# Graph attention on one core: float16 pairs, two projections in one phase, one exponential per weight, chunks of five tiles

**Profiler page.** How to read it: one execution, slowest core, us unless ns; L and a number is a source line. 1 busy time by engine, 2 the same in 40 slices (tenths; PEclk the granted TensorE clock), 3 DMA queues, 4 the chain that set the end, 5 groups by cost and what they waited for, 6 DMA issues and landing times. The chain is left out here.

```text
span 5039.0 us, 80358 instructions
## 1 busy us (share of the span) xinstructions
PE 4213.8 (84%) x30415; PEld 3114.4 (62%) x30415; DVE 2414.0 (48%) x4456; ACT 1277.2 (25%) x2773; POOL 516.8 (10%) x724
## 2 busy tenths in 40 slices
PE   4775399999999399999999797888568828879998
PEld 4775255555555255555555686787458717767777
DVE  7664533333333433333333445539842472347774
ACT  2332211111111111111111221138611421117773
POOL 4663000000000000000000000000100030012220
PEclk9887599999999699999999899889789967989999
DMA  1334411111110211111110111414332231422312
GB/s 40 83 88 127 136 46 53 53 51 52 51 51 22 79 46 54 54 51 53 50 51 22 51 38 57 147 63 139 115 107 71 65 109 59 135 63 65 85 44 85
DMA packets 339375, 354.10 MB, mean 70 GB/s; under 512 B 165717, under 2 KB 287767, under 8 KB 338882
## 3 DMA queue, kind: packets, MB, share of 16 engines
q1 hardware_dynamic: 206478, 262.20, 17.9%
q0 software_dynamic: 10528, 52.71, 3.2%
q10 hardware_dynamic: 122004, 34.01, 3.0%
HBM read 271.30 MB, written 77.41 MB: 69 GB/s over the span
## 5 line engine op out<-in xcount | busy, mean ns | idle before, releaser
L819 PE MATMUL rgcn_sums<-rgcn_counts,x_part 128*128 128x512 f16 (+1 forms) x5760 | 1022.3, 339 | 6.1 <-issue 6.1
L819 PEld LDWEIGHTS rgcn_sums<-rgcn_counts,x_part 128*128 128x128 f16 x5760 | 560.9, 98 | 459.3 <-issue 8.4
L791 PE MATMUL rgcn_prod<-rgcn_w_hi,rgcn_m_hi 128*128 128x384 f16 x2160 | 707.1, 327 | 22.8 <-issue 14.3
L791 PE MATMUL rgcn_prod<-rgcn_w_lo,rgcn_m_hi 128*128 128x384 f16 x2160 | 707.0, 327 | 0.0
L791 PE MATMUL rgcn_prod<-rgcn_w_hi,rgcn_m_lo 128*128 128x384 f16 x2160 | 707.0, 327 | 0.0
L849 ACT ACTIVATE rgcn_m_hi<-rgcn_mean 128x512 f16<-128x512 f32 (+1 forms) x324 | 172.7, 551 | 1774.0 <-DVE rgcn_mean L883 1632.6
L894 DVE SCALAR_TENSOR_TENSOR rows<-rgcn_prod,rgcn_unscale,rows 128x384 f32<-128x384 f32 x360 | 221.9, 617 | 576.7 <-PE rgcn_prod L791 576.7
L883 DVE TENSOR_TENSOR rgcn_mean<-rgcn_sums,rgcn_inv 128x512 f32<-128x512 f32 (+1 forms) x288 | 161.0, 586 | 672.1 <-PE rgcn_sums L819 662.1
L204 PE MATMUL adj_acc<-adj_hot_column,adj_hot_source 128*128 128x144 f16 x4000 | 305.3, 237 | 99.4 <-ACT adj_count L360 77.3
L204 PEld LDWEIGHTS adj_acc<-adj_hot_column,adj_hot_source 128*128 128x128 f16 x4000 | 287.6, 104 | 102.9 <-issue 92.1
L791 PEld LDWEIGHTS rgcn_prod<-rgcn_w_hi,rgcn_m_hi 128*128 128x128 f16 x2160 | 212.1, 98 | 165.7 <-issue 17.0
(11 more groups left out here) (381 smaller groups left out, 7923.4 us busy)
## 6 DMA issues: line engine op xcount, KB each, us to landing
rgcn_counts<-edge_counts SPq DMA_DIRECT2D x320, 128.0 KB, 2.1
rgcn_w_raw<-L_gnn_W POOLq DMA_DIRECT2D x16, 2304.0 KB, 9.6
edge_counts<-adj_stage ACTq DMA_DIRECT2D x80, 320.0 KB
agg_counts<-all_counts SPq DMA_DIRECT2D x80, 256.0 KB, 2.6
res_none<-no_edge SPq DMA_DIRECT2D x20, 640.0 KB, 4.5
agg_counts<-all_counts SPq DMA_DIRECT2D x90, 128.0 KB, 2.1
experts_raw<-L_ffn_W SPq DMA_DIRECT2D x8, 1152.0 KB, 5.7
rgcn_counts<-edge_counts SPq DMA_DIRECT2D x160, 56.5 KB, 1.8
```

Source lines behind the costliest of these rows:

```text
L791: last = pe.matmul(prod[h][:, 0:HD], a[k][:, f, at], b[w_k][:, f, half(h)], start=f == 0 and b is w_hi and a is m_hi, stop=f == KB - 1 and ...
L819: last = pe.matmul(sums[f][:, 0:width(c)], part[:, s, f * P:(f + 1) * P], counts[:, s % CS, 0:width(c)], start=s == 0 and part is x_hi, st ...
```

**Timings so far.**

| what | value |
|---|---|
| time, median of 3 runs | 5046.93 us (5043.26 to 5049.72) |
| the profiled execution | 5040.68 us, span 5039.0 us |
| first product of the residual of layer 1; last of the main projection | 3177.4; 3366.0 us |
| aggregation 1, window 3450 to 3500 us: busy | TensorE 40.4, VectorE 46.5, ScalarE 43.2, GpSimd 0 of 50 us |
| first product of the residual of layer 2; last of the main projection | 3735.8; 3926.0 us |
| aggregation 2, its products | 3942.6 to 4050.6 us |
| aggregation 2, window 4000 to 4050 us: busy | TensorE 50.0, VectorE 26.7, ScalarE 24.0, GpSimd 0 of 50 us |

**Task.**

```python
def gat_conv(x, edge_index, W, a_src, a_dst, bias, heads, out_ch, concat):
    ...
    xl = (x @ W).reshape(n, heads, out_ch)
    alpha_src = jnp.einsum('nhc,hc->nh', xl, a_src)
    alpha_dst = jnp.einsum('nhc,hc->nh', xl, a_dst)
    e = jax.nn.leaky_relu(alpha_src[src] + alpha_dst[dst], 0.2)
    m = jax.ops.segment_max(e, dst, num_segments=n)
    e = jnp.exp(e - m[dst])
    s = jax.ops.segment_sum(e, dst, num_segments=n)
    alpha = e / (s[dst] + 1e-16)
    msg = xl[src] * alpha[:, :, None]
    out = jax.ops.segment_sum(msg, dst, num_segments=n)
    ...
h0 = x
h = gat_conv(x, edge_index, W1, a_src1, a_dst1, b1, HEADS, HID, True)
h = layer_norm(h, g1, be1)
h = jax.nn.relu(h)
h = h + (h0 @ Wr1 + br1)
h1 = h
h = gat_conv(h, edge_index, W2, a_src2, a_dst2, b2, 1, OUT_DIM, False)
h = layer_norm(h, g2, be2)
h = h + (h1 @ Wr2 + br2)
```

**Patch.** All operands of the graph attention's matmuls become float16 pairs, scaled by powers of two, in place of float32r pairs. The residual and the main projection of a layer share one phase with four jobs of 512 (layer 1) or 384 columns (layer 2) in place of eight and six of 256; a job's scale comes from the largest weight, which is reduced over partitions by a store and a broadcast load. The columns of ones are written in that phase. The aggregation forms the maximum of the two logits first (on VectorE) and takes one exponential; its steps are 128 sources by 640 destinations in both layers; GpSimd makes the low part. In layer 2 the weights of all 20 steps stay in memory, and TensorE goes through them one destination tile after the other. The scales of the logits' weights and of the second layer's features are found by some small operations of VectorE in the phases that make them (the latter from a bound on the layer norm's output).

```diff
+def project_pair_phase(nc, name, f_hi, f_lo, f_unscale, kbs, jobs, most_dram, beside=None, ones=None):
...
+                        for kb in range(kbs):
+                            for a, b in ((0, 0), (0, 1), (1, 0)):
+                                last = pe.matmul(prod[i % 4][:, 0:w], f[a][:, kb, t * P:(t + 1) * P],
+                                                 w_parts[b][j % 2][:, kb, 0:w], start=kb == 0 and (a, b) == (0, 0),
+                                                 stop=kb == kbs - 1 and a == 1)
...
+                def send_most(j):
+                    act.wait_ge(most_made, j + 1)
+                    act.dma_start(most_dram[j % 2].rearrange("(p o) -> p o", o=1), most[:, j % 2:j % 2 + 1])\
+                        .then_inc(most_out[j % 2], 16)
+
+                def fetch_most(j):
+                    act.wait_ge(most_out[j % 2], (j // 2 + 1) * 16)
+                    act.dma_start(most_row[:, j % 2, :], most_dram[j % 2].partition_broadcast(P))\
+                        .then_inc(most_in[j % 2], 16)
+
+                def weight(j):
+                    act.wait_ge(small, (j + 1) * SMALL)
...
+                    act.activation(w_hi[j % 2][:, :, 0:w], raw[j % 2][:, :, 0:w], ACT.Copy,
+                                   scale=scale[:, j % 2:j % 2 + 1]).then_inc(w_hi_s, 1)
...
+                def find_most(j):
+                    v.wait_ge(raw_in[j % 2], (j // 2 + 1) * 16)
...
+                    v.tensor_reduce(most[:, j % 2:j % 2 + 1], raw[j % 2][:, :, 0:jobs[j][1]], mybir.AxisListType.XY, ALU.max,
+                                    apply_absolute_value=True).then_inc(most_made, 1)
...
 def aggregate_phase(...):
...
+        CT, CW = 5, 5 * P
...
-        chunks = CHUNKS if B == 1 else [(t, 2) for t in range(0, NT, 2)]
...
+        WHOLE = B > 1
+        RING = G * S if WHOLE else 4
...
-                    act.activation(e1[:, n % 2, 0:nt * P], shift[:, h % 2, 0, at], ACT.Exp, bias=cols[:, s, h:h + 1])
-                    act.activation(e2[:, n % 2, 0:nt * P], shift[:, h % 2, 1, at], ACT.Exp,
-                                   bias=source_fifth[:, s, h:h + 1]).then_inc(e_made, 1)
+                    act.activation(e[:, n % 2, :], larger[:, n % 2, :], ACT.Exp, bias=source_more[:, 0, s, h:h + 1])\
+                        .then_inc(e_made, 1)
...
+            @block.gpsimd
+            def _(pool):
+                for n in range(len(steps)):
+                    pool.wait_ge(hi_s, n + 1)
+                    pool.tensor_tensor(p_lo[:, n % RING, :], weight[:, n % 4, :], p_hi[:, n % RING, :], ALU.subtract)\
+                        .then_inc(lo_s, 1)
...
-                def second_part(n):
-                    nt = steps[n][3]
-                    v.wait_ge(hi_s, n + 1)
-                    v.tensor_tensor(p_lo[n % 4][:, 0:nt * P], weight[:, n % 3, 0:nt * P],
-                                    p_hi[n % 4][:, 0:nt * P].bitcast(F32), ALU.subtract).then_inc(lo_s, 1)
...
+                    v.scalar_tensor_tensor(out=larger[:, n % 2, :], in0=shift[:, h % 2, 0, at],
+                                           scalar=source_more[:, 1, s, h:h + 1], in1=shift[:, h % 2, 1, at],
+                                           op0=ALU.add, op1=ALU.max).then_inc(larger_s, 1)
...
+                    v.scalar_tensor_tensor(out=weight[:, n % 4, :], in0=e[:, n % 2, :], scalar=1.0,
+                                           in1=counts[:, n % 4, :], op0=ALU.min, op1=ALU.mult).then_inc(weight_s, 1)
...
+                if WHOLE:
+                    for g in range(G):
+                        for k in range(CT):
+                            room(g, k)
+                            for s in range(S):
+                                if k == 0:
+                                    pe.wait_ge(lo_s, g * S + s + 1)
+                                last = product(g * S + s, g, k, s)
+                            last.then_inc(used, 1)
...
 def gat_layers(...):
...
-        project_phase(nc, "res1", f_hi, f_lo, KB, [
...
-        project_phase(nc, "xl1", f_hi, f_lo, KB, [
...
-        ones_phase(nc, "ones1", xl_hi, xl_lo, [j * (c1 + 2) + c1 for j in range(heads)])
...
+        project_pair_phase(nc, "proj1", f_hi, f_lo, n_unscale, KB, jobs, most,
+                           beside=lambda ph: Maxima(ph, heads, ident, cols, src_rows, no_edge_dram, shifts),
+                           ones=(xl_hi, xl_lo, [h * (c1 + 2) + c1 for h in range(heads)]))
```

More of the change, by code:

```diff
@@ L1 @@
+import math
 from contextlib import ExitStack, contextmanager
@@ L523, in _, with norm_phase @@
                 v.reciprocal(inverse[:, :], least[:, :]).then_inc(made, 1)
-def norm_phase(nc, name, x, ident, tokens=None, features=None, keep=None, load=None,
+def norm_phase(nc, name, x, ident, tokens=None, features=None, f_scale=None, keep=None, load=None,
                after=None):
@@ L651 @@
 X_SCALE = 2.0 ** 10
+XL1_FACTOR, XL2_FACTOR = 2.0 ** -20, 2.0 ** -25
 def power_below(v, sem, at, top, power, scale):
@@ L1334, in __init__ @@
         self.wa_row = ph.sb("wa_row", [n, rest])
-        self.wa_hi, self.wa_lo = ph.sb("wa_hi", [P, kbs, P], F32R), ph.sb("wa_lo", [P, kbs, P], F32R)
+        self.top, self.power, self.scale, self.unscale = (ph.sb(x, [n, 1]) for x in (
+            "wa_top", "wa_power", "wa_scale", "wa_unscale"))
+        self.wa_hi, self.wa_lo = ph.sb("wa_hi", [P, kbs, P], F16), ph.sb("wa_lo", [P, kbs, P], F16)
         self.blank = ph.sb("blank", [P, kbs, P])
-        self.row = ph.sb("row", [P, NP])
+        self.row = ph.sb("row", [n, NP])
         self.acc = ph.ps("logit_acc", [P, 3, 512])
@@ L1402, in vector_end @@
     def vector_end(self, v):
-        n = 2 * self.heads
+        n, halves = 2 * self.heads, self.halves()
         v.wait_ge(self.wa_made, 1)
-        for b, (c0, c1) in enumerate(self.halves()):
-            v.tensor_copy(self.wa_row[:, c0:c1], self.acc[0:n, b, 0:c1 - c0]).then_inc(self.wa_taken, 1)
+        v.tensor_reduce(self.top[:, :], self.acc[0:n, 0:2, 0:halves[0][1]], mybir.AxisListType.XY, ALU.max,
+                        apply_absolute_value=True).then_inc(self.small, 1)
+        v.wait_ge(self.small, 1)
+        power_below(v, self.small, 1, self.top[:, :], self.power[:, :], self.scale[:, :])
+        v.tensor_scalar(self.unscale[:, :], self.power[:, :], self.f_unscale[0:n, 0:1], 1.0 / F16_TOP, ALU.mult,
+                        ALU.mult).then_inc(self.small, 1)
+        for b, (c0, c1) in enumerate(halves):
+            v.tensor_scalar(self.wa_row[:, c0:c1], self.acc[0:n, b, 0:c1 - c0], self.scale[:, 0:1], None, ALU.mult)\
+                .then_inc(self.wa_taken, 1)
         v.wait_ge(self.wa_turned, 1)
@@ L1636, in _, with turn_pair_phase, ready, where @@
                     side.vector_end(v)
+def turn_pair_phase(nc, name, rows, blocks, ident, f_hi, f_lo, scale, after=None):
+    with Phase(nc, name) as ph:
+        turned_s, hi_made, lo_made = (ph.sem(x) for x in ("turned", "hi_made", "lo_made"))
+        steps = [(t, f, min(4, blocks - f)) for t in range(NT) for f in range(0, blocks, 4)]
+        def ready(engine):
+            engine.wait_ge(lo_made, len(steps))
+        follower = after(ph, ready) if after else None
+        turned = [ph.ps(f"turned{k}", [P, 4, P]) for k in range(4)]
+        def where(t, f, n):
+            return slice(None), slice(f, f + n), slice(t * P, (t + 1) * P)
+        with nc.Block() as block:
+            @block.sync
+            def _(sp):
+                if follower:
+                    follower.sync_begin(sp)
+                    follower.sync_end(sp)
+            @block.tensor
+            def _(pe):
+                for i, (t, f, n) in enumerate(steps):
+                    if i >= 4:
+                        pe.wait_ge(lo_made, i - 3)
+                    for k in range(n):
+                        last = pe.transpose(turned[i % 4][:, k, :], rows[:, t, (f + k) * P:(f + k + 1) * P],
+                                            ident[:, :])
+                    last.then_inc(turned_s, 1)
+                if follower:
+                    follower.tensor(pe)
+            @block.scalar
+            def _(act):
+                for i, (t, f, n) in enumerate(steps):
+                    act.wait_ge(turned_s, i + 1)
+                    act.activation(f_hi[where(t, f, n)], turned[i % 4][:, 0:n, :], ACT.Copy, scale=scale[:, 0:1])\
+                        .then_inc(hi_made, 1)
+                if follower:
+                    follower.scalar(act)
+            @block.vector
+            def _(v):
+                if follower:
+                    follower.vector_begin(v)
+                for i, (t, f, n) in enumerate(steps):
+                    v.wait_ge(hi_made, i + 1)
+                    v.scalar_tensor_tensor(out=f_lo[where(t, f, n)], in0=turned[i % 4][:, 0:n, :], scalar=scale[:, 0:1],
+                                           in1=f_hi[where(t, f, n)], op0=ALU.mult, op1=ALU.subtract).then_inc(lo_made, 1)
+                if follower:
+                    follower.vector_end(v)
```

(134 more changed lines are left out.)

321 lines of the change are left out of this document (234 added, 87 removed).

**Outcome.** Change in run time: +0.19%.

| kernel | median | span |
|---|---|---|
| before | 5048.41 us (5043.26 to 5051.04, 20 runs) | 5039.0 us |
| after the change | 5058.23 us (5055.39 to 5061.76, 20 runs) | 5056.4 us |

The ratio after to before is 1.0019, 95% interval 1.0013 to 1.0026: slower by 9.8 us. The profiled executions differ by 17.4 us, of which that of before accounts for much: at 5040.68 us it lies 7.7 us under its median. The first and the last line of the next table are phases that the change all but leaves alone, and 6.2 us of the 17.4 lie there.

The account below looks back on a forecast made before the run. Aggregation 1 was taken as bound by VectorE, aggregation 2 by TensorE. Terms +30 (aggregation 1), +12 (aggregation 2), -12 (projections), +8 (logits, bound), minus about 10, gave +28 us: 5075 us, range 4990 to 5110.

Parts of the forecast that it names:

- The direction and the mechanism: Whole kernel: slower by 28 us (chance 0.55), as VectorE and GpSimd passes side by side run nearly one after the other.
- the 0.2%: Whole kernel: the band around the time before, given chance 0.12, against 0.33 for faster and 0.55 for slower.
- the first aggregation: Aggregation 1, bound by VectorE: 80 steps of 3.2 us, 255 us in all against 221, counted as 30 us lost.
- passes that miss each other: Deduction from the summed terms, about 10 us, for VectorE and GpSimd passes that do not run side by side.
- The 0.92: Aggregation step: factor on VectorE's 1.64 us plus GpSimd's 1.5 us, for passes that run nearly one after the other.
- the eviction: Aggregation 1, VectorE: 0.3 us per step, added in full on top of the two engines' passes.
- the forecast's other side: Aggregation 1: GpSimd's float16 output takes less of what is shared; about 165 us, kernel about 4985 us; no separate chance.
- The projections: Both projections: about 10 us of products, the 12 us break and phase of ones saved, about 20 us added; 6 won each.
- the phase of ones: Projections: a separate phase that goes away, counted among the savings without a size of its own.
- The second aggregation: Aggregation 2, bound by TensorE: ten first steps at the slower rate with TensorE nearly empty, about 12 us lost.
- the logits and the bound: Work for the logits and the bound: adds 8 us in all.

**Why the prediction was wrong in size.**

The kernel became 9.8 us slower (ratio 1.0019, interval 1.0013 to 1.0026); 28 us were forecast. The direction and the mechanism held, though the measured 0.19% lies just inside the 0.2% to which the forecast gave a chance of 0.12. One term carried most of the error: the first aggregation, put at 30 us longer, less about 10 us for passes that miss each other, measured 0.3 us shorter.

**Main cause of the outcome: the savings of the change are given back at the places where they arise.** The products of the projections are 63 us shorter (36 us by the float16 products, 27 us by the break between the two halves, which is gone), and the search for the largest weight ahead of them costs 44.6 us (with a constant in its place the kernel took 5013.66 us). The aggregation lost a VectorE pass per step, and GpSimd, to which it went, slows the two that are left from 0.82-0.88 to 2.02 us while it runs. With the low part back on VectorE the kernel took 5038.71 us, 20 us less than the changed kernel and 0.18% less than the one before: moving the low part is what turns the change from a small gain into a small loss.

**The first aggregation was forecast 30 us longer and came out equal (221.4 and 221.1 us). This is the step that failed.** The forecast took 0.92 of the sum of the passes when alone (2 x 0.82 us on VectorE, 1.5 us on GpSimd), 2.89 us, and then added 0.3 us per step for the eviction (VectorE's passes that divide the finished sums): 3.2 us. The measured mean is 221.1 / 80 = 2.76 us. Both parts were too long.

The passes: two steps without an eviction between them take 5.42 us in the trace after the change, 2.71 us each. The 0.92 held, but the times alone were shorter. Without GpSimd beside them VectorE's two passes make a step of 1.53 us, since each starts before the record of the last one ends, and GpSimd's shortest pass takes 1.39 us: 0.92 x (1.53 + 1.39) = 2.69 us. Over 80 steps this is about 14 us.

The eviction: its five passes read the accumulators and one tile, and take 0.48 us each with or without GpSimd beside them. Meanwhile GpSimd finishes what it has, and the two steps that follow run at 1.53 us each. So in ten steps an eviction takes about 3.4 us and the two faster steps give back 2.4 us: it adds 0.1 us a step, not 0.3, which is 16 us over 80 steps. The 10 us for passes that miss each other covered only a part of that. Even so not all of the eviction is free of GpSimd: its small operation over 5 columns took 0.88 to 0.95 us beside a GpSimd pass and 0.23 us without.

The Trainium skill, SBUF — State Buffer, section "Who interferes with whom", says that a VectorE instruction with two inputs in SBUF contends with a GpSimd instruction that reads SBUF, and that one with at most one such input, outside the 2-port modes, does not. Both halves agree with this trace: 2.02 against 0.82 to 0.88 us for the passes over two tiles, 0.48 us either way for the eviction's passes over the accumulators and one tile.

**That VectorE and GpSimd slow each other was shown, not only argued.** With GpSimd's pass cut to 16 columns, all else equal, VectorE's passes were all at 0.82 to 0.88 us, the first aggregation fell from 221 to 154 us, and the kernel to 4982.54 us. The wait goes both ways: that short GpSimd pass took 0.76 us beside VectorE's passes over two tiles and 0.21 us beside an eviction. Had the two engines been independent, as the forecast's other side had it (about 165 us for the first aggregation), the change would have been clearly faster.

**The projections were forecast 6 us shorter each; they won about 4 and 8 us, in part by luck.** The forecast set 10 us of shorter products, 12 us of break and the phase of ones against about 20 us ahead of the first product. Measured, the products alone won 18 us per layer and the break 12.5 and 14.3 us. The way to the first product grew by 28 us per layer; without the scaling of the logits' weights, which the forecast counted elsewhere, by 27 and 24 us. So the gain and the cost were both put too low, and the errors cancel. That the phase of ones is gone does not show: the first product of each aggregation came 2.8 and 5.4 us later after the last one of the projection.

Most of the way is the search, 22 us: 3.4 us of the maximum, 17.1 us in which VectorE waits for a store of 128 values and their broadcast, and the small steps of the scale. The rest can be read from the two traces, layer 1 and layer 2: 2.1 and 0.9 us by the larger load, 3.0 and 2.2 us by the larger split, 0.8 and 3.5 us by the logits; these were not tried one by one. Of the wait 5 us were a queue behind other loads: with those loads issued later the wait fell to 12.1 us and the kernel to 5047.34 us. The rest is the two transfers' own time: in that run the store took 7.3 us and the broadcast 4.9 us while nothing else was moved.

**The second aggregation was forecast 12 us longer, the logits and the bound 8 us.** The second aggregation's products take 4.6 us more and begin 5.4 us later after the last projection: 10 us, near the forecast. The layer norm with the bound takes 5.8 us more, 3.3 of them one reduction over 3072 columns; with the logits' 0.8 and 3.5 us this makes 10 us.

**The strongest other side of the forecast** was that GpSimd's float16 output would leave VectorE free. It did not: VectorE's passes stretched from 0.82 to 2.02 us, much as in the layer norm of the kernel before (0.91 to 2.51 us). GpSimd's inputs are still a float32 and a float16 tile; that this is the reason was not tried.

**What to carry to other kernels.**

Before a pass over two tiles is moved from VectorE to GpSimd, look in the trace for a place where both run such passes at once, and add the two times where they overlap; here the move cost 20 us although it took one of VectorE's three passes away. While VectorE's passes read the accumulators, GpSimd's passes run undisturbed, so that time should not be added in full on top. A scale that has to go through memory and back costs its full latency ahead of the first product (22 us per layer here), and the shorter products mostly pay for it. Finding it in an earlier phase, beside other work, is the way out that these runs suggest; it was not tried, nor was the constant scale together with the low part on VectorE.

**What the runs showed of the hardware that was not expected.**

- A store of 128 single values from 128 partitions took 11.7 us to land beside large loads and 7.3 us without them; the transfers of 256 KB in the same phase landed in 2.4 us at the median.
- A VectorE pass that waits for nothing starts about 0.08 us before the last one's record ends: two passes recorded at 0.88 and 0.82 us make a step of 1.53 us, and three at 0.82 to 0.88 us one of 2.37 us. Sums of recorded lengths overstate an engine that never waits.
- A GpSimd pass over 16 columns took 0.76 us beside VectorE's passes over two tiles and 0.21 us beside its passes over the accumulators and one tile, while VectorE's passes kept their 0.82 to 0.88 us. GpSimd's pass over 640 columns took 1.94 us in the one case and 1.39 us in the other.
